# Which count TensorE waits for first: 31 waits written ahead of their steps

## The diff under test

A `wait` is written in the program ahead of 31 of TensorE's steps. Each asks for a count that the step behind it asks for itself, which `wait` then leaves out there. The diff, each added line with the step behind it:

```diff
+            wait(s_xn, 1)
             features(0, bank=0)
...
+            wait(s_xf, 1)
             logits(0, bank=1)
+            wait(s_xhi, 1)
             gate_up(0, 0, bank=2)
...
+            wait(s_cwp[0], 1)
             weights_t(0, bank=3)
...
+            wait(s_xn, 2)
             features(1, bank=6)
...
+            wait(s_stack[0][0], 1)
             two_max((0, 0, 0, 0), (0, 0, 1, 0), banks=(6, 4))
...
+            wait(s_stack[0][1], 1)
             two_max((0, 1, 0, 0), (0, 1, 1, 0), banks=(2, 0))
+            wait(s_xn, 4)
             features(3, bank=6)
...
+            wait(s_less, 2)
             max_and_scores((0, 3, 0, 0), (0, 1, 0, 1), banks=(2, 6))
...
+            wait(s_kept[0], 1)
             values(0, 0, 0, bank=0)
...
+            wait(s_lo, 2)
             select(1, banks=(0, 1, 2, 3))
...
+            wait(s_stack[1][0], 1)
             max_scores(1, 0, 0, 0, bank=4)
...
+            wait(s_at, 1)
             max_and_scores((1, 0, 1, 0), (0, 2, 0, 0), banks=(2, 6))
+            wait(s_max[0], 5)
             two_max((1, 0, 0, 1), (1, 0, 1, 1), banks=(0, 4))
...
+            wait(s_max[1], 6)
             scores_and_max((0, 3, 0, 1), (1, 1, 0, 0), banks=(6, 4))
...
+            wait(s_max[0], 7)
             max_and_scores((1, 1, 1, 0), (0, 3, 0, 0), banks=(6, 4))
...
+            wait(s_p[0], 4)
             scores_and_max((1, 0, 0, 0), (1, 1, 1, 1), banks=(2, 4))
...
+            wait(s_kept[1], 4)
             values(0, 3, 0, bank=0)
+            wait(s_max[1], 8)
             max_and_scores((1, 2, 0, 0), (1, 0, 1, 1), banks=(2, 4))
...
+            wait(s_p[1], 6)
             max_and_scores((1, 2, 1, 0), (1, 0, 1, 0), banks=(6, 4))
...
+            wait(s_max[1], 9)
             max_and_scores((1, 2, 1, 1), (1, 1, 0, 0), banks=(4, 6))
...
+            wait(s_kept[1], 5)
             values(1, 0, 1)
+            wait(s_p[0], 7)
             scores_and_max((1, 1, 0, 1), (1, 3, 0, 0), banks=(2, 6))
...
+            wait(s_xa, 1)
             scores(1, 2, 0, 1, bank=0)
...
+            wait(s_p[0], 9)
             two_scores((1, 2, 1, 0), (1, 2, 1, 1), banks=(2, 0))
...
+            wait(s_less, 8)
             two_scores((1, 3, 0, 1), (1, 3, 0, 0), banks=(2, 0))
...
+            wait(s_cwp[2], 1)
             weights_t(2, bank=0)
...
+            wait(s_at, 8)
             heads_t(1, bank=3)
...
+            wait(s_atf, 2)
             project(1, bank=2)
...
+            wait(s_xn, 6)
             features(5, bank=0)
...
+            wait(s_xf, 6)
             logits(3, bank=2)
```

## What the kernel has to compute

```python
x = x + 0.5 * ffn(layernorm(x), Wg, W1, W2, Ws1, Ws2)   # x: (8, 512, 128)
x = x + attention(layernorm(x), Wq, bq, Wk, bk, Wv, bv, Wo, bo)
x = x + 0.5 * ffn(layernorm(x), Wg, W1, W2, Ws1, Ws2)   # same weights

def ffn(x):                       # 16 experts, the best 2 of each row, hidden 64; one shared expert, hidden 128
    scores = softmax(x @ Wg.T);  wk, idx = top_k(scores, 2)
    cw = sum(one_hot(idx, 16) * wk[..., None], axis=1)
    h = gated(einsum('td,edh->teh', x, W1))          # gated(y): u * silu(g), y split into u, g
    return einsum('te,teh,ehd->td', cw, h, W2) + gated(x @ Ws1) @ Ws2

def attention(x):                 # 16 heads of 8, causal, q and k rotated by position
    q, k, v = heads(x @ Wq.T + bq), heads(x @ Wv.T + bv), heads(x @ Wk.T + bk)
    p = softmax(causal(rotate(q) @ rotate(k).T / sqrt(128)))
    return merge(p @ v) @ Wo.T + bo
```

## Where the time went without the edit

| what | value |
|---|---|
| time, median of 3 runs | 106.24 us (106.09 to 111.84) |
| the profiled execution's own time | 105.93 us |
| its span on the slowest core | 104.1 us (all cores: 103.6 to 104.1) |
| granted TensorE clock | 1.0 on all cores |
| TensorE busy | 98.3 us, 1226 products |
| VectorE busy | 76.3 us |
| ScalarE busy | 65.5 us |
| GpSimd busy | 46.6 us |

### Profiler output for the unedited kernel

How to read it: one execution, slowest core, us unless ns; L and a number is a source line. 1 busy time by engine, 2 the same in 40 slices (tenths; PEclk the granted TensorE clock), 3 DMA queues, 4 the chain that set the end, 5 groups by cost and what they waited for, 6 DMA issues and landing times.

```text
span 104.1 us, 3124 instructions; the slowest of 8 cores (103.6 to 104.1 us)
## 1 busy us (share of the span) xinstructions
PE 98.3 (94%) x1226; PEld 80.2 (77%) x1226; DVE 76.3 (73%) x206; ACT 65.5 (63%) x125; POOL 46.6 (45%) x93
## 2 busy tenths in 40 slices
PE   5999999999999999989899999999999999999990
PEld 2357998999999767757765667665786999999990
DVE  5558789928577689999999798887805472876951
ACT  5066956993842252977675968979998932696100
POOL 7507865569795021162624624344286592400000
PEclk9999999999999999999999999999999999999999
DMA  2799998100000000000000000000000000000101
GB/s 56 143 222 283 318 272 202 35 0 0 0 9 0 0 6 0 3 0 6 0 6 0 0 6 0 0 6 3 6 0 0 0 6 0 0 0 0 50 6 50
DMA packets 2702, 4.42 MB, mean 42 GB/s; under 512 B 384, under 2 KB 1536, under 8 KB 2560
## 3 DMA queue, kind: packets, MB, share of 16 engines
q1 hardware_dynamic: 2688, 4.22, 15.8%
HBM read 3.96 MB, written 0.26 MB: 41 GB/s over the span
## 4 chain that ended last, share of the span: by engine, by line
PE 82%; DVE 7%; ACT 5%; issue 2%; POOL 2%; POOLq 0%
PE ps L353 25%; PE ps L384 15%; PE ps L571 9%; PE ps L603 5%; PE ps L460 4%; DVE neg_max L1381 4%; PE ps L509 4%; PE ps L344 4%; PE ps L395 3%; PE ps L609 2%; PE ps L470 2%; PE ps L313 2%; PE ps L581 2%; ACT probs_a L1068 1%; PE ps L323 1%
## 5 line engine op out<-in xcount | busy, mean ns | idle before, releaser
L353 PE MATMUL ps<-xf_parts,up_parts 128*128 128x256 f32 x216 | 30.2, 289 | 0.2 <-POOL up_parts L843 0.2
L353 PEld LDWEIGHTS ps<-xf_parts,up_parts 128*128 128x128 f32 x216 | 27.0, 189 | 0.8 <-POOL up_parts L843 0.7
L384 PE MATMUL ps<-c_downs,hid 128*128 128x128 f32 x144 | 18.0, 275 | 0.0
L1381 DVE TENSOR_REDUCE neg_max<-ps 128x2 f32<-128x768 f32 (+1 forms) x16 | 16.7, 1084 | 1.5 <-PE ps L470 1.3
L384 PEld LDWEIGHTS ps<-c_downs,hid 128*128 128x128 f32 x144 | 17.1, 192 | 0.1
L853 POOL TENSOR_TENSOR hid<-product,spread 128x512 f32<-128x512 f32 x10 | 12.7, 1284 | 8.6 <-ACT spread L1034 7.0
L1068 ACT ACTIVATE probs_b<-ps 128x1024 f32<-128x1024 f32 (+1 forms) x16 | 14.1, 921 | 2.6 <-PE ps L509 2.5
L1306 DVE TENSOR_TENSOR product<-ps,act 128x512 f32<-128x512 f32 x16 | 10.8, 686 | 3.0 <-PE ps L353 2.7
L1042 ACT ACTIVATE act<-ps 128x512 f32<-128x512 f32 (+1 forms) x20 | 10.6, 561 | 1.7 <-PE ps L353 1.7
L460 PE MATMUL ps<-stacked 32*128 32x256 f32 (+1 forms) x96 | 9.4, 315 | 1.0 <-DVE neg_max L1381 0.3
L509 PE MATMUL ps<-q_less,stacked 32*128 32x256 f32 (+1 forms) x96 | 9.4, 305 | 0.4
(11 more groups left out here) (116 smaller groups left out, 175.5 us busy)
## 6 DMA issues: line engine op xcount, KB each, us to landing
c_rows<-in_rows SPq DMA_DIRECT2D x1, 1026.0 KB, 13.4
probs_b<-in_w_up SPq DMA_DIRECT2D x4, 256.0 KB, 5.7
c_late<-in_late SPq DMA_DIRECT2D x1, 512.0 KB, 10.2
c_selectors<-in_selectors SPq DMA_DIRECT2D x1, 320.0 KB, 6.7
c_downs<-in_downs SPq DMA_DIRECT2D x1, 320.0 KB, 7.9
x_all<-in_x SPq DMA_DIRECT2D x2, 128.0 KB, 4.4
c_downs<-in_downs SPq DMA_DIRECT2D x1, 256.0 KB, 8.0
probs_b<-in_w_up SPq DMA_DIRECT2D x1, 128.0 KB, 4.1
```

The lines of the kernel that those rows point to most:

```text
L353: last = mm(bank[:, i * HALF:(i + 1) * HALF], up_parts[a][:, ch, side, :], xf_parts[n][:, b, :], start=(e == 0), stop=(e == len(UP_TERMS) ...
L384: last = mm(out, hid[:, k % HID_SLOTS, j * HALF + i * P:j * HALF + (i + 1) * P], c["w_down"][:, UNITS[u][j], :], start=first, stop=(u == N ...
L1381: v.tensor_reduce(out[:, i], two[:, :, 0:(3 + i) * P], AX.X, ALU.max, negate=True).then_inc(s_max[p], 1)
```

## Forecast, written ahead of the run

The prediction took TensorE to bound the kernel, busy 98.3 of 104.1 us. Five pieces gave 0.73 - 0.25 = 0.48 us, taken as 0.5: 106.24 - 0.5 = 105.7 us, between 105.1 and 106.4 us.

## On the chip

Change in run time: -1.0%.

The changed kernel takes 105.27 us (median, 105.02 to 105.94). Against the kernel before, the ratio is 0.9898 with a 95% interval of 0.9865 to 0.993: 1.0% faster, 1.08 us of 106.24. The time lies inside the forecast range, and the gain is twice what was forecast. The profiled execution took 105.02 us, with spans of 102.9 to 103.3 us on its cores and the clock granted in full.

The account below looks back on a forecast made before the run.

Parts of the forecast that it names:

- The forecast's mechanism: At 31 TensorE steps the last count is held by the product, the others passed while TensorE stands; 0.5 us gain.
- strongest way to the other side: Counts written first not last or not staying with the product: some 10 steps start 0.12 us after release; 106.9 us.
- the sum of 0.48 us: Attention: five pieces of issue, 0.73 us together, each brought to a start 0.05 us after release; gain 0.48 us.
- the five longest pieces of issue on the chain: Issue before TensorE products in attention: 0.25, 0.14, 0.11, 0.12 and 0.11 us, each expected to become 0.05 us.
- smaller gaps: Gaps left out of the sum that may add some gain; no size given.
- VectorE may take some back: VectorE feeds the reordered steps and may take back some of the gain; no size given.
- the first (0.25 us, at the first row maxima): Piece of issue before the first row-maximum products in attention, 0.25 us, expected to become 0.05 us.
- the one at 60.33 us (0.12 us): Piece of issue before a later pair of products in attention, 0.12 us, expected to become 0.05 us.
- The 0.11 us at 56.70, The last, 0.11 us at 66.35: Piece of issue before a later pair of products in attention, 0.11 us, expected to become 0.05 us.
- 0.14 us at 44.75: Piece of issue before a later pair of products in attention, 0.14 us, expected to become 0.05 us.

Follow-up runs that it names:

- seven of them: Changed kernel with only seven of its 31 waits written first, where TensorE's traces showed lasting gains; ratio 0.999 to the kernel before, 106.0 us.
- six of them: Changed kernel with only six of its 31 waits written first, chosen from TensorE's and VectorE's rows; ratio 0.9924 to the kernel before, 105.83 us.
- the other twenty-four: Changed kernel without the seven waits, the other 24 of 31 written first; ratio 0.995 to the kernel before, 105.72 us.
- the other twenty-five: Changed kernel without the six waits, the other 25 of 31 written first; ratio 0.9938 to the kernel before, 106.06 us.

## Review

### Why the direction was right and the size was not

**What bounds the kernel.** The forecast said that TensorE bounds it at full clock and that nothing is computed less. This held: 1226 products before and after, 98.3 and 97.7 us busy. The main cause of the outcome, 1.0% less time, is the order of the waits alone. Of a step's counts the one written first is held by the product, and the others stand ahead of it in instructions of their own. If the last to come is among those, TensorE is about 0.1 us late for each instruction by which it stands ahead of the product. Two kernels show it that both had 26 waiting instructions more than the changed one, for counts reached long before. With these added so that they stand alone and the late counts stay on the products, the kernel ran as the changed one: ratio to before 0.9911, and 62.41 us, against 62.39, for the stretch from the first head selection to the last products down. With the added counts on the products and the late counts alone, it ran 1.1% slower than before (1.0108, 64.23 us). The number of waiting instructions costs next to nothing, the place of the late count does.

**The forecast's mechanism** was this one, and so was its strongest way to the other side: late counts standing alone at some 10 steps and 106.9 us. The run with the late counts forced to stand alone at 26 steps took 107.33 us, so that way is real; it was not what the change did.

**The step that failed is the sum of 0.48 us.** The forecast was 105.7 us, 0.5 us less than before. It took the five longest pieces of issue on the chain (0.25, 0.14, 0.11, 0.12, 0.11 us), and brought each to 0.05 us. It named smaller gaps, and that VectorE may take some back, but put no figure on either. The measured ratio is 0.9898, 1.08 us, 0.74 us of it in the stretch from the first head selection to the last products down (63.13 to 62.39 us on the cores' medians). The table follows TensorE through this stretch. It gives by how many us a product starts earlier than in the kernel before, counted from the first head selection, on the median core:

| product (its start before, us) | all 31 reordered | seven of them | six of them | late counts alone at 26 |
|---|---|---|---|---|
| first row maxima (36.58) | 0.20 | 0.20 | 0.20 | 0.05 |
| row maxima and scores, s_less 2 (44.89) | 0.35 | 0.34 | 0.19 | -0.16 |
| second head selection, s_lo 2 (47.67) | 0.29 | 0.19 | 0.28 | -0.20 |
| scores and row maxima, s_p[0] 4 (56.82) | 0.53 | 0.19 | 0.35 | -0.49 |
| the scores one step later (57.28) | 0.38 | 0.19 | 0.36 | -0.49 |
| values, s_kept[1] 4 (58.20) | 0.51 | 0.28 | 0.45 | -0.50 |
| row maxima and scores, s_p[1] 6 (60.45) | 0.60 | 0.31 | 0.47 | -0.52 |
| values, s_kept[1] 5 (63.30) | 0.69 | 0.40 | 0.57 | -0.62 |
| scores, s_xa 1 (66.46) | 0.68 | 0.30 | 0.47 | -0.72 |
| last 32 products down (97.97) | 0.74 | 0.30 | 0.46 | -1.10 |

(At the first row maxima the late count stands two instructions ahead both before and in the last column.) Two things were off in the sum.

- *The issue pieces undercount.* At the values with s_kept[1] 5 the chain before had 0.02 us of issue, yet the product came 0.08 us sooner after the one ahead of it (0.46 to 0.38 us); at the values with s_kept[1] 4 it had 0.07 us, and 0.14 us was gained (0.50 to 0.36 us). The end of the product ahead is modelled and covers part of such a gap. The distance from start to start shows it.
- *The pieces are not those that last.* Of the five, the first (0.25 us, at the first row maxima) brought 0.20 us and the one at 60.33 us (0.12 us) 0.09 us, both for good. The 0.11 us at 56.70 was given back a step later (0.53 us ahead, then 0.38). What 0.14 us at 44.75 brought was waited away at the second head selection, which hangs on VectorE, busy for 21.5 of the 22 us from 37 to 59: the six, which lack it, are as far ahead there as all 31. The last, 0.11 us at 66.35, brought nothing more, but kept what was there: all 31 hold their lead at that step, the six lose 0.1 us. The remaining 0.45 us of the 0.74 came from places that the sum left out: 0.09 us at the second head selection's own late count, 0.10 us between it and 55.9 us, 0.12 and 0.09 us at the two steps of values, and 0.05 us behind 63.3 us.

**Which steps carry the gain.** Seven steps picked from TensorE's rows alone brought 0.30 us of the 0.74, the other twenty-four 0.38. Six picked with VectorE's rows beside them brought 0.46, against 0.6 to 0.7 expected, and the other twenty-five 0.22. So most of it sits in few steps, but taking some out makes others matter, and reading one trace did not tell the set exactly.

**The rest.** 1.08 - 0.74 = 0.34 us is not accounted for by the stretch. Much of it need not be there: the interval of the ratio reaches from 0.7 to 1.35%, and 0.74 us is its lower end. The time is that of the slowest core, and the first 35 us start the cores 0.3 to 0.6 us apart in the same execution. The mean span of a core at full clock is 104.03 us before (144 spans, of executions that were timed beside other variants) and 103.25 us after (80 spans): 0.78 us, nearly the stretch's 0.74. Five waits are reordered in the first 35 us. They were not tried by themselves, but five profiled kernels have them and three do not: the median core's first head selection starts at 34.65 to 34.88 us with them and at 34.80 to 34.93 us without, 0.06 us apart on the mean. So they bring little, if anything.

### What to carry to other kernels

Where a step waits for several counts, write first the one that comes last, and look in the compiled program whether it then stays with the instruction, as it did here. Each instruction by which it stands ahead cost about 0.1 us wherever it was what the engine waited for. Waits on counts long reached were as good as free (26 for 0.02 us) as long as the late count was on the product; between the late count and the product they cost that 0.1 us each. Size such a gain from the distances between the starts of products, with the releasing engine's rows beside them, and measure it over a stretch on which the cores agree, not by the time of the slowest core.

### What the runs showed of the hardware

- 26 more waiting instructions on TensorE, none of them between a late count and its product, cost 0.02 us in all (62.39 to 62.41 us). That they are gone through while TensorE waits or still works off earlier products fits this, but was not measured by itself.
- At the same step a late count costs 0.08 to 0.11 us for each instruction by which it stands ahead of the product (0.38, 0.46 and 0.57 us from start to start for none, one and two; 0.05, 0.15 and 0.25 us from the end of the operation waited for). The profile shows it as little or nothing, or as issue. The Trainium skill, in "Perfetto Trace Analysis", section "Sequencer-only Instruction (DRAIN, etc)", has the sequencer ready for the next instruction only once the wait, the execution and its update are through, and only the execution recorded; the three distances agree with a serial cost of each waiting instruction that no row names. Which part of it takes the 0.1 us no run here shows.
- A stretch of 63 us agreed within 0.06 us over the cores at full clock in six of the eight kernels (within 0.10 and 0.27 us in the other two: the twenty-four alone, and the late counts alone), while the starts of that stretch lay up to 1.1 us apart in one execution (34.51 to 35.60 us, with the seven).
